# Last steps of a fused attention and feed-forward kernel: one block, down blocks grown a step earlier, a deferred output projection by halves, products split by bank

## The chip, the cores and the metric

The kernel runs on one core of a Trainium2 chip. The metric is device time in microseconds (us) of one execution. TensorE (PE) multiplies and transposes into the eight PSUM banks, ScalarE (ACT) and VectorE (DVE) move and split what it made, GpSimd (POOL) does small elementwise work, SyncE (SP) issues the DMAs. Each engine runs its own program in order; semaphores tie them together.

## The reference

32 batches of 128 tokens with 256 features, two layers in a row:

```
Q, K, V = x_norm @ Wq.T, ctx @ Wk.T, ctx @ Wv.T      # 16 heads of 16
scores  = Q K^T / 4 - slope[h] * (query_pos - key_pos), masked
e       = exp(scores - max);  attn = e / (1 + sum(e));  x = x + (attn @ V) @ Wo.T
h       = layernorm(x) @ W_exp + b_exp               # 1024 hidden features
h       = gelu(butterfly(h, up_weights) + up_bias)   # 10 stages of 2x2 mixes
y       = butterfly(h, down_weights) @ W_con + b_con + down_bias
out     = x + y
```

A butterfly stage pairs feature i with i + 2**stage and applies a 2x2 matrix to each pair. It is linear, so the kernel folds the butterflies into the two weight matrices.

## The kernel before

**Groups and steps.** The 32 batches are 8 groups of 4 (`G`, `GB`; 512 tokens). `step` is called for 11 steps, -2 to 8, on every engine; in a step up to four groups are at work: one has its score maxima taken (`maxima`), one is attended (`attend`), one projected (`project`), one has keys and values made (`value`). PE goes through turns `i` of a step: `score_half` (scores of one batch and one half of the heads into slot 0 = banks 0 and 1), `weigh` (with the values, bank 4), `turn_heads` and `turn_attn` (transposes of the weighed heads into bank 5 and of the attention into banks 6 and 7), `turn_max`. ACT takes exponentials out of slot 0 (`exp`), heads out of bank 4 (`take_heads`), and the high half of the attention (a value rounded to the matmul's type; DVE subtracts it from the exact one for the low half). A score waits until ACT has read the one before out of its bank. At the step's end PE makes the output projection of the attended group into slot 1 (banks 2 and 3), 12 matmuls for each half, and DVE adds it to `x_all` (L1019).

**Butterflies beside attention.** The last steps also fold the weights. Seven stages are block diagonal: DVE grows 128x128 blocks out of factors (`grow_blocks`, L892), the last three mix whole chunks (`mix_start` on ACT, then DVE or POOL). Step 6 ("up blocks") loads the up factors, grows the up blocks and multiplies them with W_exp (`exp_blocks`). Its last DMA loads the down factors. Step 7 ("up mixes") mixes; at its end PE scores half 0 of group 7 ahead, makes the output projection of group 6, and DVE grows the down blocks. Step 8 ("products") attends group 7 and makes five products through slot 1 at turns 0, 1, 3, 5, 7 (`PRODUCT_TURNS`): product 0 transposes the down blocks, 1 and 2 multiply with W_con, 3 and 4 transpose the up weights. ACT copies the 1024 columns of a product as one instruction (`take_product`, L770), DVE subtracts them for the low half (L909), a turn later. Then come the transposes of group 0's normalised tokens (`turn_ffn_tokens`, L373), the last attention turn, and the last output projection, which waits until product 4 is out of slot 1.

**Feed-forward stage.** It stands in a second `nc.Block()`, behind a barrier of all engines. For each group and hidden chunk `c` PE does `up` (six matmuls into one of four `HB` banks 2, 3, 6, 7; L1367), ACT takes GELU twice (L1318 in full, L1319 rounded), DVE the low half (L1333), and PE, two chunks later (`LAG`), `down` (12 matmuls into banks 4 and 5; L1379). POOL prepares x plus the biases (L1299), DVE adds (L1340), SP stores.

**Order.** Nothing is scheduled by a planner: the order on each engine is the program's. The code of the steps from 1 on stands twice for PE, once without and once with mask matmuls; a register chooses at run time, and the masked copy is jumped over.

## Time and profile before

| what | value |
|---|---|
| median of 3 runs | 505.62 us (505.28 to 510.02) |
| the profiled execution, its span | 509.96 us, 508.1 us |
| PE, DVE, ACT, POOL busy | 457.7, 314.9, 286.6, 185.8 us |
| chain that ended last | PE, L1379 18% and L1367 17% of the span, followed back to 316.69 us |
| mean granted clock of TensorE | 0.968 |

Steps -2 to 6 end at about 251.5 us, step 7 at 280.7, step 8 at 316.0, and the feed-forward stage runs from 316.69 to the end. Busy times say how much an engine had to do, not what the span waits for: that is in the chain and in the idle time ahead of an instruction.

### The profile page before, as it was taken

The numbers are of one execution on the slowest core, as the hardware profiler recorded it, in microseconds if no ns is written. First come the engines' busy times: TensorE is split into PE (matmuls) and PEld (weight loads), VectorE is DVE, ScalarE is ACT, GpSimd is POOL, SyncE is SP. The second block draws the span as 40 slices with busy tenths as digits, with TensorE's granted clock in tenths as the row PEclk, the third lists the DMA queues.
The fourth block names the chain that finished last, engine by engine and source line by source line (L and its number), as shares of the span: only waits on it lengthen the run. The fifth ranks groups of instructions, "written<-read, shape, count | busy, mean of one in ns | idle before, by whom it ended". The sixth has DMA issues, their size and how long they took to land. (4 is left out here: it accounts for less than half of the span.)

```text
span 508.1 us, 11114 instructions
## 1 busy us (share of the span) xinstructions
PE 457.7 (90%) x4208; PEld 386.3 (76%) x4208; DVE 314.9 (62%) x644; ACT 286.6 (56%) x533; POOL 185.8 (37%) x323
## 2 busy tenths in 40 slices
PE   0849869999999999998988796999999999999996
PEld 0646647978878797886866565899999999998995
DVE  5857749686896968679397354435455464446342
ACT  2433246677776877766595653555645455555451
POOL 4244325177585867734085320203031120303010
PEclk9978979999999999999997998999999999999999
DMA  8789797978759494868800000001101010101011
GB/s 252 254 250 238 231 225 237 273 225 219 219 173 242 135 243 140 219 198 280 229 5 5 0 3 3 1 1 41 41 0 41 0 41 0 41 0 41 1 41 43
DMA packets 28927, 61.36 MB, mean 121 GB/s; under 512 B 5090, under 2 KB 22242, under 8 KB 25314
## 3 DMA queue, kind: packets, MB, share of 16 engines
q1 hardware_dynamic: 28884, 60.77, 41.7%
q8 instruction: 29, 0.48, 0.4%
q14 instruction: 14, 0.11, 0.1%
HBM read 42.80 MB, written 17.56 MB: 119 GB/s over the span
## 5 line engine op out<-in xcount | busy, mean ns | idle before, releaser
L1379 PEld LDWEIGHTS psum<-attend_mem,attend_mem 128*128 128x128 f32 x768 | 97.9, 191 | 3.3
L1379 PE MATMUL psum<-attend_mem,attend_mem 128*128 128x256 f32 x768 | 100.2, 283 | 0.0
L1333 DVE TENSOR_TENSOR attend_mem<-odd_stack_mem,attend_mem 128x512 fp32r<-128x512 f32 x64 | 48.3, 755 | 83.3 <-ACT attend_mem L1319 83.3
L1367 PE MATMUL psum<-project_mem,value_mem 128*128 128x512 f32 x384 | 96.3, 392 | 1.4 <-PEq L473 1.4
L1318 ACT ACTIVATE odd_stack_mem<-psum,hid_bias 128x512 f32<-128x512 f32 x64 | 44.1, 690 | 86.7 <-PE psum L1367 85.2
L847 DVE TENSOR_REDUCE neg_max<-psum 128x4 f32<-128x512 f32 x128 | 81.3, 679 | 16.8 <-PE psum L1046 16.3
L1367 PEld LDWEIGHTS psum<-project_mem,value_mem 128*128 128x128 f32 x384 | 69.0, 189 | 13.8 <-issue 1.6
L1299 POOL TENSOR_TENSOR odd_stack_mem<-x_all,bias_sum 128x1024 f32<-128x1024 f32 x8 | 19.2, 2400 | 155.1 <-DMA out_x<-odd_stack_mem 134.4
L700 ACT ACTIVATE exps_mem<-psum 128x512 f32<-128x512 f32 x128 | 69.0, 594 | 5.7 <-PE psum L1046 5.7
L628 POOL TENSOR_TENSOR project_mem<-project_mem,project_mem 128x512 bf16<-128x512 f32 x32 | 37.6, 1186 | 29.8 <-ACT project_mem L740 29.8
L1046 PE MATMUL psum<-odd_stack_mem,odd_stack_mem 102*128 102x128 bf16 (+1 forms) x512 | 42.5, 223 | 6.3 <-DMA odd_stack_mem<-pos_scr 3.1
L1046 PE MATMUL psum<-attend_mem,attend_mem 102*128 102x128 bf16 (+1 forms) x512 | 43.1, 221 | 3.0 <-DVE project_mem L872 1.1
L1319 ACT ACTIVATE attend_mem<-psum,hid_bias 128x512 fp32r<-128x512 f32 x64 | 43.7, 682 | 0.0
L1046 PEld LDWEIGHTS psum<-odd_stack_mem,odd_stack_mem 102*128 102x128 bf16 (+1 forms) x512 | 31.2, 99 | 14.2 <-issue 3.6
L1046 PEld LDWEIGHTS psum<-attend_mem,attend_mem 102*128 102x128 bf16 (+1 forms) x512 | 31.4, 98 | 12.8 <-issue 6.9
L1105 PE MATMUL psum<-project_mem,project_mem 128*128 128x512 f32 x96 | 28.8, 457 | 3.0 <-DVE project_mem L983 3.0
L708 ACT ACTIVATE heads_t<-psum 128x512 f32<-128x512 f32 x32 | 19.2, 599 | 20.1 <-PE psum L1061 20.1
L654 POOL TENSOR_SCALAR down_x<-down_x,mixw 128x256 f32<-128x256 f32 x24 | 22.2, 932 | 19.3 <-ACT down_tmp L765 19.3
L352 DVE TENSOR_SCALAR project_mem<-x_all,mean_var,rstd 128x256 f32<-128x256 f32 (+1 forms) x64 | 27.4, 484 | 1.5 <-POOL rstd L362 1.5
L1105 PE MATMUL psum<-value_mem,project_mem 128*128 128x512 f32 x96 | 27.3, 425 | 0.0
L1105 PEld LDWEIGHTS psum<-project_mem,project_mem 128*128 128x128 f32 x96 | 20.7, 223 | 8.1 <-DVE project_mem L983 3.7
L1133 PE MATMUL psum<-ident,project_mem 128*128 128x128 f32 x64 | 10.5, 317 | 18.0 <-DVE project_mem L352 17.3
(113 smaller groups left out, 756.0 us busy)
## 6 DMA issues: line engine op xcount, KB each, us to landing
part_scr<-project_mem SPq DMA_DIRECT2D x32, 384.0 KB, 4.0
attend_mem<-part_scr SPq DMA_DIRECT2D x16, 384.0 KB
odd_stack_mem<-part_scr SPq DMA_DIRECT2D x16, 384.0 KB
x_all<-in_x SPq DMA_DIRECT2D x8, 512.0 KB, 4.6
project_mem<-in_ctx_t SPq DMA_DIRECT2D x8, 512.0 KB, 6.3
attend_mem<-part_scr SPq DMA_DIRECT2D x16, 256.0 KB
odd_stack_mem<-part_scr SPq DMA_DIRECT2D x16, 256.0 KB
out_x<-odd_stack_mem SPq DMA_DIRECT2D x8, 512.0 KB, 2.8
```

The source lines that it names most:

```text
L352: last = nc.vector.tensor_scalar(xn[:, b, :], xg[:, b, :], mean_var[:, b, 0:1], rstd[:, b:b + 1], ALU.subtract, ALU.mult)
L628: nc.gpsimd.tensor_tensor(part(n, 2), rest[:, n % 2], part(n, 1), ALU.subtract)\
L654: nc.gpsimd.tensor_scalar(ends[o], ends[1], second[o], None, ALU.mult).then_inc(mix_scaled, 1)
L700: nc.scalar.activation(exps[i % 2][:, 4 * q:4 * q + 4, :].rearrange("p h n -> p (h n)"), SLOT[0][:, q, :], ACT.Exp).then_inc(bank_free[0][ ...
L847: nc.vector.tensor_reduce(neg_max[:, n, b, 4 * q:4 * q + 4], SLOT[slot][:, q, :].rearrange("p (h n) -> p h n", n=P), AX_X, ALU.max, negate ...
L1046: last = nc.tensor.matmul(dst[:, j * P:(j + 1) * P], keep[0:rows, s, h, tok], move[0:rows, s, h, tok], start=(not with_masks and j == 0), ...
L1105: last = nc.tensor.matmul(dst, l, r_, start=(first_in_bank and i == 0), stop=(i == len(terms) - 1), skip_group_check=True)
L1318: nc.scalar.activation(gf[:, buf], HB[buf], ACT.Gelu, bias=hid_bias[:, c:c + 1])
L1319: nc.scalar.activation(gh[:, buf], HB[buf], ACT.Gelu, bias=hid_bias[:, c:c + 1])\
L1333: nc.vector.tensor_tensor(gl[:, buf], gf[:, buf], gh[:, buf].bitcast(F32), ALU.subtract)\
L1367: last = nc.tensor.matmul(HB[c % HID_BUFS], w[:, k, cols], t[:, k, :], start=(n == 0), stop=(n == 5))
L1379: last = nc.tensor.matmul(Y[b // 2][:, (b % 2) * DM:(b % 2 + 1) * DM], t[:, c % HID_BUFS, tok], w[:, c, :], start=(c == 0 and i == 0 and b ...
```

## The change

It does these things:

- The feed-forward stage moves into the same block; its banks become 4 to 7 for `HB` and 2 and 3 for the sums. ACT runs one GELU on a single column (`table_ready`) ahead of the first hidden chunk. POOL's first residual waits for the last additions to x.
- The down blocks get a tensor of their own (`down_block`) and are grown in step 6, behind the attention's low halves and ahead of the output additions. The down factors' DMA moves ahead of the stack loads of the second half.
- Group 6's output projection moves out of step 7 into turns 1 and 2 of step 8, a half each, with its last attention turn, the copy of that half on ACT and the subtraction on DVE at turn 0. Score half 0 of group 7 moves to turn 9 of step 7.
- Products come at turns 2, 3, 4, 6, 7; their banks are copied, subtracted and released one by one; DVE subtracts in the same turn and ahead of its mix.
- The feed-forward transposes come one turn earlier. Up chunks 0 and 1 of group 0 (`first_up`) go ahead of the last output projection, which is followed by the rest of group 0; ACT and DVE take the tokens ahead of the attention's halves.

```diff
-         factors, _, block1, _, wet, pre, block0, _, up_tmp) = region(
+         factors, _, block1, _, wet, pre, block0, down_block, _, up_tmp) = region(
...
-             ((HC, DM + 1), F32), ((HC, P), F32)],
+             ((HC, DM + 1), F32), ((HC, P), F32), ((HC, P), F32)],
             [((3, GT, 2), F32), ((UP_TMP, DM + 1), F32)])
-        blocks = [block0, block1]
+        blocks = [[block0, block1], [down_block, block1]]
...
-        PRODUCT_TURNS = (0, 1, 3, 5, 7)
+        PRODUCT_TURNS, OUTPUT_TURNS = (2, 3, 4, 6, 7), (1, 2)
...
+        HB = [PV, TURN, *PAIR_BANK]
+        Y = [psum[:, 2 + c, :] for c in range(2)]
...
+        def before(g):
+
+            return Group(g.n - 1, g.start - 1, 0)
+
+        def all_attended(eng, c):
+
+            last_group = Group(G - 1, G - 1, 0)
+            eng.wait_ge(bank_free[1][c], use(1, "output", last_group) + 1)
+
...
                         sp.dma_start(down_x[:], w_con).then_inc(wc_in, 16)
+                    if butterfly == "up blocks":
+                        sp.wait_ge(grow, BLOCK_STAGES - 1)
+                        sp.dma_start(factors[:], down_factors).then_inc(factors_in, 16)
                     if value:
...
-                    if butterfly == "up blocks":
-                        sp.wait_ge(grow, BLOCK_STAGES - 1)
-                        sp.dma_start(factors[:], down_factors).then_inc(factors_in, 16)
...
                 opening(step)
                 pipeline(pool, step)
+
+                pool.wait_ge(bias_ready, 1)
+                pool.wait_ge(h_full, 1)
+                for c in range(2):
+                    all_attended(pool, c)
+                residual(0)
+                with pool.Fori(1, G) as g:
...
-                    act.wait_ge(made_full, n + 1)
-                    nc.scalar.activation(made_pieces[n][0], SLOT[1].rearrange("p a n -> p (a n)"), ACT.Copy)\
-                        .then_inc(made_high, 1)
+                    for q in range(2):
+                        act.wait_ge(made_full, 2 * n + q + 1)
+                        half = slice(q * GT, (q + 1) * GT)
+                        nc.scalar.activation(made_pieces[n][0][:, half], SLOT[1][:, q, :], ACT.Copy).then_inc(made_high, 1)
 
...
+                        if butterfly == "products" and i == 0:
+                            attn_high("up mixes", before(attend), 1)
...
-                    if attend:
-                        for c in range(2):
-                            act.wait_ge(pair_full[c], at(pair_table, "attn", attend) + 1)
-                            nc.scalar.activation(attn_parts(butterfly)[0][:, c, :], PAIR_BANK[c], ACT.Copy).then_inc(a_high, 1)
                     if butterfly == "products":
                         take_ffn_tokens(act, 0)
+                    if attend:
+                        for c in range(1 if butterfly == "up mixes" else 2):
+                            attn_high(butterfly, attend, c)
                     if project:
 
...
                 opening(step)
                 pipeline(act, step)
+
+                act.wait_ge(bias_ready, 2)
+                nc.scalar.activation(table_ready[:], neg_half[:, 0:1], ACT.Gelu)
+                with act.Fori(0, G - 1) as g:
...
                         dve.wait_ge(factors_in, 16 * (d + 1))
-                        if d == 1:
-                            dve.wait_ge(pre_full, HC // 2)
...
 
-                    dve.wait_ge(made_high, n + 1)
                     high, low = made_pieces[n]
-                    nc.vector.tensor_tensor(low, SLOT[1].rearrange("p a n -> p (a n)"), high.bitcast(F32), ALU.subtract)\
-                        .then_inc(made_free, 1)
+                    for q in range(2):
+                        dve.wait_ge(made_high, 2 * n + q + 1)
+                        half = slice(q * GT, (q + 1) * GT)
+                        nc.vector.tensor_tensor(low[:, half], SLOT[1][:, q, :], high[:, half].bitcast(F32), ALU.subtract)\
+                            .then_inc(made_free, 1)
+
+                def attn_low(butterfly, g, c):
+
+                    high, low = attn_parts(butterfly)
+                    dve.wait_ge(a_high, 2 * g.n + c + 1)
+                    nc.vector.tensor_tensor(low[:, c, :], PAIR_BANK[c], high[:, c, :].bitcast(F32),
+                                            ALU.subtract).then_inc(pair_free[c], 1)
+
+                def add_output(g, halves=range(2)):
+
+                    for c in halves:
+                        bank_is_full(dve, 1, "output", g, c)
+                        xg = x_all[:, bass.ds(GB * g.n + 2 * c, 2), :].rearrange("p b n -> p (b n)")
+                        nc.vector.tensor_tensor(xg, SLOT[1][:, c, :], xg, ALU.add).then_inc(bank_free[1][c], 1)
 
                 def split_weight(w):
...
+                        if butterfly == "products" and i == 0:
+                            attn_low("up mixes", before(attend), 1)
+                        if butterfly == "products" and i in OUTPUT_TURNS:
+                            add_output(before(attend), (OUTPUT_TURNS.index(i),))
+                        if butterfly == "products" and i in PRODUCT_TURNS[1:]:
+                            split_product_low(PRODUCT_TURNS.index(i))
                         mix_dve(butterfly, maxima, i)
                         if butterfly == "up blocks":
                             for k in {3: (1, 2, 3), 4: (4, 5), 5: (6,)}.get(i, ()):
...
                             nc.vector.tensor_tensor(hid_bias[:], pre[:, :, DM], upb[:], ALU.add).then_inc(bias_ready, 1)
-                        if butterfly == "products" and i - 1 in PRODUCT_TURNS[1:]:
-                            split_product_low(PRODUCT_TURNS.index(i - 1))
...
                         normalise(attend, GB - 1)
-                        high, low = attn_parts(butterfly)
-                        for c in range(2):
-                            dve.wait_ge(a_high, 2 * attend.n + c + 1)
-                            nc.vector.tensor_tensor(low[:, c, :], PAIR_BANK[c], high[:, c, :].bitcast(F32),
-                                                    ALU.subtract).then_inc(pair_free[c], 1)
-                    if butterfly == "up mixes":
+                    if butterfly == "products":
+
+                        split_ffn_tokens(dve, 0)
+                    if attend:
+                        for c in range(1 if butterfly == "up mixes" else 2):
+                            attn_low(butterfly, attend, c)
+                    if butterfly == "up blocks":
                         for k in range(1, BLOCK_STAGES):
                             grow_blocks(1, k)
-                    if butterfly == "products":
-
-                        split_product_low(UP_TURNED[1])
-                        split_ffn_tokens(dve, 0)
                     if project:
                         dve.wait_ge(ctx_high, 2 * project.n + 2)
...
                             split_weight(3)
-                    if attend:
-                        for c in range(2):
-                            bank_is_full(dve, 1, "output", attend, c)
-                            xg = x_all[:, bass.ds(GB * attend.n + 2 * c, 2), :].rearrange("p b n -> p (b n)")
-                            nc.vector.tensor_tensor(xg, SLOT[1][:, c, :], xg, ALU.add).then_inc(bank_free[1][c], 1)
...
+                    if attend and i in (4, 6, 8, 10) and not (maxima and maxima.n == G - 1 and i == 10):
                         turn_attn(attend, i // 2 - 2)
 
...
-                    if n == BLOCKS_TURNED:
-                        pe.wait_ge(bank_free[1][1], use(1, "output", g))
-                        pe.wait_ge(grow, 2 * (BLOCK_STAGES - 1))
...
-                    else:
-                        pe.wait_ge(made_free, n - 1)
+                def make_product(n):
+
                     if n == UP_TURNED[0]:
                         mixed(pe, "up mixes", 2 * N_PAIR, N_PAIR - 1)
                     for q in range(2):
+                        if n == BLOCKS_TURNED:
+                            pe.wait_ge(bank_free[1][q], use(1, "output", Group(G - 1, G - 1, 0)))
+                            pe.wait_ge(grow, 2 * (BLOCK_STAGES - 1))
+                        elif n == DOWN_MADE[0]:
+                            pe.wait_ge(made_high, 2)
+                        else:
+                            pe.wait_ge(made_free, 2 * (n - 2) + q + 1)
                         for j in range(2 if n in DOWN_MADE else 4):
                             if n in UP_TURNED:
                                 k = n - UP_TURNED[0]
...
+                        last.then_inc(made_full, 1)
+
+                def output(butterfly, g, c):
+
+                    tokens_product("output", g, c, *attn_parts(butterfly), 3)
...
+                        if butterfly == "up mixes" and i == 2 * GB + 1:
+                            pe.wait_ge(max_in[0], 32 * G)
+                            score_half(0, use(0, "exp", maxima), maxima, 0, SCORE_ROWS_M, True, with_masks)
...
-                        if butterfly == "products" and i == 2 * GB + 1:
+                        if attend and 1 <= i <= 2 * GB:
+                            weigh(attend, i - 1)
+                        if butterfly == "products" and i == 2 * GB:
                             pe.wait_ge(bank_free[0][1], use(0, "exp", attend) + 2 * GB)
                             turn_ffn_tokens(pe, 0)
-                        if attend and 1 <= i <= 2 * GB:
-                            weigh(attend, i - 1)
...
+                        if butterfly == "products" and i == 0:
+                            turn_attn(before(attend), GB - 1)
+                        if butterfly == "products" and i in OUTPUT_TURNS:
+                            c = OUTPUT_TURNS.index(i)
+                            for m in range(2):
+                                pe.wait_ge(pair_free[m], at(pair_table, "attn", before(attend)) + 1)
+                            output("up mixes", before(attend), c)
                         if butterfly == "products" and i in PRODUCT_TURNS:
-                            make_product(attend, PRODUCT_TURNS.index(i))
+                            make_product(PRODUCT_TURNS.index(i))
...
                     if butterfly == "up mixes":
-                        pe.wait_ge(max_in[0], 32 * G)
-                        score_half(0, use(0, "exp", maxima), maxima, 0, SCORE_ROWS_M, True, with_masks)
                         turn_max(maxima, GB - 1)
-                    if attend:
-                        if butterfly == "products":
-                            pe.wait_ge(made_free, 4)
+                    if butterfly == "products":
+                        first_up()
+                    if attend and butterfly != "up mixes":
                         for c in range(2):
                             pe.wait_ge(pair_free[c], at(pair_table, "attn", attend) + 1)
                         for c in range(2):
-                            tokens_product("output", attend, c, *attn_parts(butterfly), 3)
+                            if butterfly == "products":
+                                pe.wait_ge(made_free, 2 * (UP_TURNED[1] - 1) + c + 1)
+                            output(butterfly, attend, c)
                             if butterfly == "up blocks" and c == 0:
                                 exp_blocks(attend, 3)
...
+                def first_up():
+
+                    for c in range(2):
+                        pe.wait_ge(t_free[c], 1)
+                    pe.wait_ge(made_free, 2 * UP_TURNED[1])
+                    for c in range(LAG):
+                        up(0, c)
...
-                def group_ffn(g, ahead):
-                    for c in range(2):
-                        pe.wait_ge(t_free[c], g + 1)
-                    for c in range(HC):
+                def group_ffn(g, ahead, begin=0):
+                    if begin == 0:
+                        for c in range(2):
+                            pe.wait_ge(t_free[c], g + 1)
+                    for c in range(begin, HC):
                         up(g, c)
+                        if begin and c == LAG:
+                            for n in range(2):
+                                all_attended(pe, n)
                         if c >= LAG and c < HC - 1:
                             down(g, c - LAG)
...
+                group_ffn(0, True, LAG)
+                with pe.Fori(1, G - 1) as g:
                     group_ffn(g, True)
                 group_ffn(G - 1, False)
```

Functions that the diff moves without a change (`hidden`, `finish`, `residual`, the store loop) are left out.

## Rows read from the trace of the kernel before

**Rows 1.** The chain of waits in order of time: start us, us, what
```profile
316.69 4.36 PE psum L1367 x18
...
498.94 4.32 PE psum L1379 x36
```

**Rows 2.** Busy time by stretch: its us, each engine, PEclk, DMA share, GB/s
```profile
251.50:316.69 65.19, 51.82 (x601) 39.70 (x599) 40.42 (x86) 38.95 (x81) 25.53 (x47) 0.90 0.03 12
```

**Rows 3.** The same view, cut finer; PE, PEld, DVE, ACT, POOL
```profile
272.50:275.20 2.70, 1.30 (x11) 0.91 (x11) 2.07 (x6) 1.35 (x3) 0.96 (x6) 0.76 0.02 5
275.20:280.70 5.50, 5.43 (x24) 5.20 (x24) 3.53 (x7) 1.17 (x4) 0.00 (x0) 0.50 0.03 7
...
285.70:291.10 5.40, 3.07 (x53) 1.91 (x50) 2.03 (x4) 5.05 (x10) 3.10 (x5) 0.99 0.00 0
291.10:294.70 3.60, 3.56 (x11) 2.78 (x12) 2.42 (x11) 0.00 (x0) 3.43 (x6) 0.54 0.02 5
...
308.10:310.66 2.56, 0.02 (x2) 0.00 (x1) 2.00 (x4) 1.57 (x3) 0.00 (x0) 1.00 0.00 0
310.66:315.30 4.64, 4.62 (x24) 4.42 (x24) 1.83 (x3) 0.00 (x0) 0.00 (x0) 0.63 0.02 4
315.30:316.69 1.39, 0.01 (x1) 0.04 (x1) 0.69 (x1) 0.24 (x1) 0.37 (x1) 1.00 0.04 12
```

**Rows 4.** Busy time of L1105 alone, step 5's output projection: PE, PEld, PEclk
```profile
217.52:220.40 2.88, 2.88 (x25) 2.82 (x23) 1.00 0.71 171
```

**Rows 5.** Instructions in order of time: start us, us, engine, line, what
```profile
282.45 0.61 PE L1046 MATMUL psum<-odd_stack_mem,odd_stack_mem 105*128 105x128 bf16 x8
...
282.99 0.65 PE L1061 MATMUL psum<-exps_mem,values 128*32 128x128 f32 x16
283.57 1.08 ACT L700 ACTIVATE exps_mem<-psum 128x512 f32<-128x512 f32 x2
...
283.73 1.99 PE L1193 MATMUL psum<-down_x,project_mem 128*128 128x256 f32 x8
284.53 0.92 ACT L765 ACTIVATE project_mem<-project_mem,mixw 128x257 f32<-128x257 f32 x2
...
287.63 0.62 ACT L708 ACTIVATE heads_t<-psum 128x512 f32<-128x512 f32 x1
...
298.48 1.09 PE L1186 MATMUL psum<-ident,project_mem 128*128 128x128 f32 x8
...
307.20 0.42 DVE L862 TENSOR_TENSOR attn<-psum,recip 128x256 f32<-128x256 f32 x1
...
307.68 0.44 PE L1082 MATMUL psum<-ident,attn 128*128 128x128 f32 x2
...
308.65 1.08 ACT L380 ACTIVATE project_mem<-psum 128x512 fp32r<-128x512 f32 x2
...
316.45 1.28 ACT L1318 ACT_TABLE_LOAD   x1 [6.72 <-PEq L473]
```

**Rows 6.** The same view, steps 6 and 7: stacks, growth, additions, score 4
```profile
241.21 0.55 SPq L519 DMA_DIRECT2D odd_stack_mem<-part_scr  x1
...
245.86 1.29 DVE L990 TENSOR_TENSOR exps_mem<-psum,exps_mem 128x512 fp32r<-128x512 f32 x2 [1.64 <-ACT exps_mem L814]
...
251.83 0.69 DVE L1019 TENSOR_TENSOR x_all<-psum,x_all 128x512 f32<-128x512 f32 x1 [1.60 <-PE psum L1105]
...
260.81 0.40 PE L1046 MATMUL psum<-attend_mem,attend_mem 105*128 105x128 bf16 x4
...
275.31 3.00 DVE L892 TENSOR_TENSOR project_mem<-project_mem,project_mem 128x64 f32<-128x64 f32 x5
```

**Rows 7.** DMA issues of 240 to 260 us: count, KB each, us to landing
```profile
project_mem<-in_down_factors SPq DMA_DIRECT2D x1, 1016.0 KB, 5.7
```

**Rows 8.** DMA queues, 315 to 317 us: packets, MB, share of 16 engines
```profile
q8 instruction: 1, 0.02, 3.0%
```

150 lines of the change are left out of this document (67 added, 83 removed).

## The prediction

> **What bounds the kernel now.** The chain of waits, read back from the last instruction, is TensorE alone from 316.69 us on, in the up and down products of the feed-forward stage [rows 1]. The eight groups leave no gap there, and the change takes no matmul out of them. The stretches of the span come next: the two steps and the hand-over ahead of the feed-forward stage, 251.5 to 316.69 us, hold 51.8 us of TensorE work in 65.2 us, and the mean granted clock is 0.90 [rows 2]. Cut finer [rows 3], one sees four kinds of loss: TensorE idle (1.4 of 2.7 us at 272.5, 2.3 of 5.4 us at 285.7, all 2.56 us at 308.1, all 1.39 us at 315.3), and three stretches in which dense work runs at a granted clock of 0.50, 0.54 and 0.63. An output projection of 24 matmuls takes 2.88 us at clock 1.00 [rows 4] and 5.43 and 4.62 us in those stretches; eight products take 1.99 us [rows 5] against 3.56. Half clock (1.2 instead of 2.4 GHz) costs 2.6 + 1.6 + 1.7 = 5.9 us. Each such stretch stands behind one in which TensorE was poorly used. So the time is lost in the order of work around the last step, and whatever brings the first down product forward from 321.05 us brings the end forward by as much.
>
> **The walk through the new order.** Both kernels are alike up to the fourth turn of the heads in "up mixes", which ends at 272.4. Durations are those of [rows 5], at full clock, with semaphores at nothing (the rows show under 0.1 us).
>
> Opening. Score half 0 of group 7 now stands ahead of the last turns: 0.6, to 273.0. The turn of the maxima waits for GpSimd's split as before (its last part ends at 273.5) and ends at 273.9, the deferred attention turn (0.44) at 274.3. ScalarE does the exponentials (1.08, to 274.1), the row copy, then the high half of the attention at 275.0; VectorE subtracts 0.68, to 275.7. TensorE covers that with score 1 and weighing 0 (0.6 each) to 275.6. Output half 0 (1.44) ends at 277.15; score 2 and weighing 1, 278.35; output half 1, 279.8. VectorE adds each half (0.69) behind it. Product 0 by banks: its first bank needs only half 0's addition, the second starts at 280.5 and ends at 281.05. In the kernel before, product 0 ends at 282.6 and neither score 1 nor 2 nor weighing 0 nor 1 was done.
>
> Middle. Each turn is score, a turn of heads or attention, weighing (1.6 to 1.8 us) plus its product: turn 3 with product 1 (1.99) to 284.85; turn 4 with product 2 to 288.45; turn 5 without one to 290.25; turn 6 with 1.09 to 292.95; turn 7 with 1.09 to 295.85. What must keep up: ScalarE has 1.08 for exponentials, 0.92 for a mix start, 0.62 for heads and two copies of about 0.56 (1.08 for two) for a product. Turn 3 is its fullest: exponentials from 281.65, mix to 283.65, product 1's banks to 285.4. VectorE's halves end at 285.0 and 286.05, just ahead of product 2 at 286.45. Before, VectorE sat behind a mix in program order and subtracted 1024 columns as one piece; TensorE waited for it ahead of the eight products of 291.1. Two half copies cost ScalarE about what one of 1024 columns did, the halves cost VectorE a little more; both stay hidden as long as these margins of 0.4 us hold.
>
> End. Weighing 7 to 296.45, the feed-forward transposes (1.09) to 297.5, attention turn to 297.9, heads to 298.5. VectorE normalises (0.9 in three instructions, the last of 0.42), TensorE turns it to 299.8; VectorE's two low halves of the tokens (1.29, as two such subtractions in [rows 6]) end at 300.7. They stand last in its queue before anything TensorE wants: the normalisation of x and product 4's halves precede them, and end by 298.0. At 300.7 up 0 and up 1 start; 12 of the 18 matmuls that took 4.36 [rows 1] are 2.9, to 303.6. The attention's two halves on ScalarE (to 300.5) and VectorE (to 302.0) lie beside them, so the output projection follows at once: 2.88, to 306.5. Up 2 (1.45) ends at 307.95; meanwhile VectorE adds the last output half (0.69) and makes the first low hidden half (0.69), to 307.9. Down 0 starts at about 308.0, instead of 321.05: **13.0 us** earlier. The barrier, its hand-over and the wait of 2.56 us at 308.1 are inside this sum.
>
> **What is taken off it.** Half clock: the sum is at full clock, though the opening still has TensorE at some 60% between 270.8 and 275.7, and just there the clock fell before. Bounds: 0 (it stays up) and 5.9 (all three stretches come back). I take 2.6, the nearest row, for the same place, and nothing for the other two, as turns 3 to 7 are dense and the two up products replace the long idle piece. Jump: after the step's code TensorE must pass over the code for masked input. Between 315 and 317 one instruction packet of 0.02 MB comes in [rows 8], around a gap of 1.39 us that the last addition and the barrier cover in part [rows 3]. Now the jump lies between the output projection and up 2 with nothing beside it: 0 to 1.4, I take 1.0, as 0.7 us of the gap came behind the addition. The Trainium skill, Runtime: NRT & Kernel Launch, section Instruction fetch mechanics, has it that a taken branch outside the engine's window stops it until the page has come; by that rule the whole 1.4 would be due and the sum 0.4 us smaller.
>
> **Moves at no cost, and their covers.** The load of the down factors (1016 KB, 5.7 us to landing [rows 7]) goes from the end of SyncE's work in "up blocks", where it was issued at 248.7 (275.1 is where its data was used), to 241.7, ahead of eight stack loads for group 7 (the first issued at 241.21 [rows 6]) and one move of maxima. The 5.7 us were measured behind such stacks, so I take the same: landed at 247.4. The stacks' second half comes up to 5.7 us later, at most near 256; it and the moved maxima are first read by score 4, at 260.8 [rows 6]. VectorE is free at 247.15 (the two subtractions of 245.86), grows from 247.4 for 3.2 us (3.00 and one of 0.18) to 250.6 and adds output half 0 until 251.3; half 1 is added at 251.83 as now [rows 6]. Its room is 0.5 us: if the factors land after 247.9, each microsecond goes into the start of "up mixes". Growing leaves 275.1, where it covered nothing that TensorE wanted. GELU's table load (1.28 [rows 5]) runs from 300.5 to 301.8, ahead of up 0's end at 302.1: hidden; without that cover at most 1.3. GpSimd's residual (2.4 us) waits for the last addition and is wanted only 20 us later. The feed-forward groups keep instructions, order and waits; other banks for the same tiles: nothing, as no row sets these banks apart; if one group took 1 us more, all eight would cost 8.
>
> **Sum.** 13.0 - 2.6 - 1.0 = 9.4 us. This is against the profiled execution: 509.96 to 500.6, span 508.1 to 498.7. The median of the runs, 505.62, lies 4.3 lower and the three runs scatter from 505.28 to 510.02; I take the same 9.4 off the median: **496.2 us**. If the 4.3 us of scatter are half clock in these very stretches, the median gains less (up to 4.3, to 500.5).
>
> **Rivals.**
> (A) *Forecast*, 0.62: 492.5 to 499.5.
> (B) *Nothing comes off*, 0.14: the clock stays up and the jump costs nothing; 13.0, 492.6 us, and 491 if the opening's waits are shorter too. For: from 274.3 on TensorE waits nowhere over 0.2 us in the walk. Against: the mean clock is 0.76 from 272.5 to 275.2 [rows 3] after the poor use that both orders share.
> (C) *ScalarE sets the last step*, 0.21: a score may follow only when the exponentials of the one before are out of the bank, and turn 3 leaves 0.4 us. If TensorE keeps the 2.3 us of idling of 285.7 to 291.1 and the 1.6 of half clock that follow it, the gain is 9.4 - 3.9 = 5.5: 500.1 us, on either side of the 1% bound. For: ScalarE was busy 5.05 of 5.4 us there [rows 3]. Against: it was so because two mixes and a product fell together, and they are now apart.
> (D) *Slower*, 0.03: the factors, first in the queue, reach SBUF so late that VectorE holds both output additions of "up blocks", and with them the slot of the next maxima scores. Loss = landing minus 247.9. It decides from a landing at 257.3 on, where the gain of 9.4 is eaten; a landing at 262.4, 21 us behind its issue, gives 510.7, 1% slower. For: the additions stand behind the growth in VectorE's order. Against: 5.7 us to landing in a queue as full.
> That nothing changes in fact: the wait of 2.56 us and the barrier are gone by construction, so this is no case beyond C.
>
> **From cases to numbers.** About 1% (5.06 us) is what a measurement of this kernel can tell from no change; the bound is 500.56. Faster: all of A and B and 0.08 of C, 0.84; within 1%: the other 0.13 of C; slower: D, 0.03. Range: B's far end, 491, to C with 1.5 us of scatter, 501.5.
>
> **What the profile after would show.** First down product at 311.6 (321.05 less 9.4), within 308 to 315; last group's products still 23.4 us apart. Right: no idling above 0.5 us between 276 and 298 on TensorE, one stretch of half clock within 273 to 282, an instruction packet and a gap near 1 us between the last output projection and up 2. For C: waits of score instructions for the exponentials of over 0.5 us in turns 3 to 6. For D: growing that ends later than 251.1 and scores waiting for additions at 252. Wrong would be: half clock in the feed-forward stage, or a loss at the jump above 1.4.

## The result, and the profile after

The changed kernel takes **502.41 us** (median of 20 runs, 499.84 to 506.35), the kernel before 505.55 us (20 runs, 504.37 to 510.02). The ratio is 0.9918 with an interval of 0.9898 to 0.9939: the gain is real and about 0.8%, a third of the 9.4 us forecast, and the time lies 0.9 us beyond the forecast range. The profiled execution took 503.83 us with a span of 502.1 us, 6.0 us less than the one before. One run of the kernel before in a later set took 641 us at a mean granted clock of 0.657 and is left out of every comparison.

The signs named in advance came in part. The first down product starts at 312.27 us, 0.7 behind the 311.6 forecast; this is luck in part, as the working out below shows. TensorE waits nowhere more than 0.44 us from 278 to 301 us, as forecast. But there are two gaps, together 2.4 us, where one near 1 us was expected, the half clock stands in another place, and the groups are 23.56 us apart instead of 23.40.

The chain of waits now ends as before in the up and down products. The stretches of the span show the last step. The columns are those of [rows 3], and the stretches answer to those there:

```profile
251.50:257.00 5.50, 3.78 (x42) 3.19 (x41) 5.33 (x10) 2.12 (x5) 0.00 (x0) 1.00 0.66 156
257.00:262.00 5.00, 4.57 (x60) 3.24 (x58) 4.02 (x8) 4.17 (x10) 3.46 (x4) 0.56 0.04 8
...
275.30:281.00 5.70, 4.36 (x51) 3.48 (x52) 3.03 (x7) 4.91 (x12) 2.46 (x8) 1.00 0.04 9
281.00:287.00 6.00, 5.65 (x77) 4.76 (x76) 3.42 (x8) 4.92 (x11) 3.06 (x4) 1.00 0.00 0
287.00:293.00 6.00, 6.00 (x62) 4.86 (x54) 3.36 (x12) 5.06 (x11) 4.50 (x6) 1.00 0.01 3
293.00:299.00 6.00, 5.82 (x92) 4.44 (x94) 3.69 (x11) 4.95 (x10) 0.00 (x0) 1.00 0.01 3
...
307.00:311.00 4.00, 2.62 (x22) 2.42 (x21) 2.26 (x4) 0.85 (x2) 0.71 (x1) 1.00 0.02 4
311.00:316.00 5.00, 3.96 (x23) 3.31 (x23) 4.78 (x10) 1.27 (x2) 2.41 (x2) 1.00 0.03 7
```

Between 281 and 299 us TensorE is busy for 17.5 of 18 us at full clock, where [rows 3] showed a stretch at 3.07 of 5.40 and one at a clock of 0.54. Two things are wrong around this good piece. Between 251.5 and 257 TensorE lacks 1.7 us, and half clock follows (0.56). At the end, 307 to 316 us, it lacks 2.4 us.

TensorE in order of time names both (the first line is the first maxima scores of "up mixes", the others are around up 2 and down 0; a bracket gives the idle time ahead and what ended it):

```profile
255.46 0.90 PE L1143 MATMUL psum<-odd_stack_mem,odd_stack_mem 102*128 102x128 bf16 x8 [1.59 <-DVE x_all L982]
...
309.11 0.28 PE L1202 MATMUL psum<-w_ol,exps_mem 128*128 128x256 f32 x1
310.77 1.66 PE L1391 MATMUL psum<-project_mem,value_mem 128*128 128x512 f32 x6 [1.38 <-issue]
312.27 0.39 PE L1411 MATMUL psum<-attend_mem,attend_mem 128*128 128x256 f32 x2
313.70 1.45 PE L1411 MATMUL psum<-attend_mem,attend_mem 128*128 128x256 f32 x10 [1.04 <-issue]
```

And VectorE in the first of those places, with the load of the down factors that it waits for, which answers to [rows 7]:

```profile
251.49 0.19 DVE L948 TENSOR_TENSOR project_mem<-project_mem 128x32 f32<-128x32 f32 x1 [2.74 <-DMA project_mem<-in_down_factors]
251.72 3.00 DVE L948 TENSOR_TENSOR project_mem<-project_mem,project_mem 128x64 f32<-128x64 f32 x5
254.63 1.28 DVE L982 TENSOR_TENSOR x_all<-psum,x_all 128x512 f32<-128x512 f32 x2
...
project_mem<-in_down_factors SPq DMA_DIRECT2D x1, 1016.0 KB, 8.5
```

The load took 8.5 us from issue to landing, not 5.7, and everything behind the growth of the blocks came late.

**A ledger by sections.** Every run below is read with the same four marks on TensorE: (A) start to the fourth turn of the maxima in "up blocks"; (B) from there to the first such turn in "up mixes"; (C) to the fourth one in "up mixes"; (D) to up 3 of group 0, which holds the last step; (E) to the end. In us, of the profiled executions:

| kernel | A | B | C | D | E | span |
|---|---|---|---|---|---|---|
| before, first profile | 241.27 | 11.64 | 18.12 | 51.29 | 185.78 | 508.1 |
| before, second profile | 240.26 | 11.58 | 18.13 | 47.71 | 185.72 | 503.4 |
| after, first profile | 242.87 | 13.43 | 19.01 | 39.67 | 187.12 | 502.1 |
| after, second profile | 242.35 | 12.74 | 18.13 | 39.97 | 187.11 | 500.3 |
| after, third profile | 240.59 | 11.90 | 18.13 | 41.26 | 187.02 | 498.9 |

A is the same code in all kernels, and over the 20 profiles of this study it scatters from 239.5 to 242.9 us. In the first two profiles after, B is 1.2 to 1.8 us longer, D 7.7 to 11.6 us shorter, E 1.3 to 1.4 us longer; the third shows how far one execution is from the next. The ledger raises five questions: why is D so different in the two profiles of before; what are the two gaps in D; what does the late load cost; why does E, which the change was to leave alone, take longer; and is A's 1 to 2 us scatter.

### The profile page after: what moved, and what is told of

It reads as the page before. It is cut to its first block, busy times and chain, and to the rows that moved or that the text cites. A ratio compares the mean times of both kernels' runs of the same rounds, so it can differ in the third digit from the quotient of the medians.

```text
span 502.1 us, 11099 instructions
## 1 busy us (share of the span) xinstructions
PE 453.4 (90%) x4208; PEld 382.6 (76%) x4208; DVE 319.7 (64%) x648; ACT 280.8 (56%) x533; POOL 186.5 (37%) x323
## 4 chain that ended last, share of the span: by engine, by line
PE 70%; DVE 10%; DMA 8%; SPq 4%; issue 3%; POOL 2%; ACT 2%; DVEq 0%; POOLq 0%; ACTq 0%
PE psum L1411 18%; PE psum L1391 18%; PE psum L1202 13%; PE psum L1143 8%; PE psum L1158 5%; SPq L531 3%; DVE neg_max L905 2%; DMA attend_mem<-pos_scr 2%; DMA part_scr<-project_mem 2%; PE psum L1168 2%; DMA project_mem<-in_down_factors 2%; DMA odd_stack_mem<-pos_scr 2%; PE psum L1179 2%; PE psum L1230 1%; PE psum L374 1%
## 5 line engine op out<-in xcount | busy, mean ns | idle before, releaser
L1095 DVE TENSOR_TENSOR attend_mem<-odd_stack_mem,attend_mem 128x512 fp32r<-128x512 f32 x64 | 51.9, 813 | 78.5 <-ACT attend_mem L881 78.5
L1391 PE MATMUL psum<-project_mem,value_mem 128*128 128x512 f32 x384 | 98.0, 396 | 2.2 <-issue 1.4
L1143 PE MATMUL psum<-attend_mem,attend_mem 102*128 102x128 bf16 (+1 forms) x512 | 44.4, 227 | 2.6 <-DVE project_mem L930 1.1
L1143 PEld LDWEIGHTS psum<-attend_mem,attend_mem 102*128 102x128 bf16 (+1 forms) x512 | 32.7, 101 | 12.9 <-issue 7.9
L1202 PE MATMUL psum<-value_mem,value_mem 128*128 128x256 f32 x192 | 26.5, 289 | 0.0
```

What stands on the lines that cost most here:

```text
L1095: nc.vector.tensor_tensor(gl[:, buf], gf[:, buf], gh[:, buf].bitcast(F32), ALU.subtract)\
L1143: last = nc.tensor.matmul(dst[:, j * P:(j + 1) * P], keep[0:rows, s, h, tok], move[0:rows, s, h, tok], start=(not with_masks and j == 0), ...
L1202: last = nc.tensor.matmul(dst, l, r_, start=(first_in_bank and i == 0), stop=(i == len(terms) - 1), skip_group_check=True)
L1391: last = nc.tensor.matmul(HB[c % HID_BUFS], w[:, k, cols], t[:, k, :], start=(n == 0), stop=(n == 5))
```

## Experiments

**The two kernels again.** Both ran once more on another chip (before 505.70 us, after 501.96 us, 3.7 us apart, ratio 0.9919, 0.9891 to 0.9946). What was expected of the kernel before: 

> The kernel before once more, for the trace of a second execution. Theory S (scatter): the first profiled execution, 509.96 us, lay 4.4 us over its median of 505.55, and the losses that I read there (half clock ahead of the feed-forward stage, 5.9 us in three stretches) are partly this one execution's. Expected then: a time near 505.5 and less than 4 us of half clock between 272 us and 316 us. Rival: all three stretches of half clock are there again, and the 4.4 us lie in the first 80 us, which both kernels share.

What was expected of the changed kernel: 

> The changed kernel again, the mark for the kernels of this call. Both theories: 0.992 of before, within 0.003. The step 'up blocks' should show VectorE waiting for the down factors for over 2 us once more if the late landing (8.5 us after issue) is no accident of one execution.

The stretches of that second profile of before, cut as in [rows 3]:

```profile
275.20:280.70 5.50, 4.21 (x51) 3.63 (x49) 3.96 (x7) 1.18 (x3) 0.00 (x0) 1.00 0.01 2
...
291.10:294.70 3.60, 3.36 (x52) 2.38 (x53) 2.15 (x5) 2.51 (x6) 1.26 (x2) 1.00 0.00 0
...
305.00:310.00 5.00, 3.96 (x20) 3.97 (x21) 2.87 (x4) 0.10 (x1) 0.00 (x0) 0.66 0.02 3
```

Two of the three stretches of half clock on which the forecast stood are not there; only the one of the last output projection is. The time, 505.21 us, and the 1.7 us of half clock are as the theory of scatter has them. The same program has these stretches in some executions and not in others. Of 72 further runs of the kernel before on five chips, 55 took 504.0 to 507.2 us with a mean clock of 0.973 to 0.986, and 17 took 508.1 to 510.2 us, all but one at 0.967 or 0.968, the clock of the first profile. The profile that the forecast read was of this rarer, longer kind. Against the commoner one D was 47.71 us long, and only 7.7 us came off. The changed kernel's second profile shows the late load again: VectorE waited 2.11 us for it.

### The jump

```diff
-                with pe.If(any_masked < 1):
-                    pipeline(pe, partial(step, False), 1)
-                with pe.Else():
+                with pe.If(any_masked > 0):
                     pipeline(pe, partial(step, True), 1)
+                with pe.Else():
+                    pipeline(pe, partial(step, False), 1)
```

In the changed kernel: 

> Changed kernel, the two copies of the steps' code for TensorE in the other order: the masked copy first, the unmasked one second, so that the far jump is taken at the start of step 1 and the code of the feed-forward stage follows directly on the last step. Theory J (the jump costs 1.4 us between the output projection and up 2, and another 1.0 us in down 0): the gaps of 1.38 and 1.04 us go, 1.5 to 2.5 us faster than the changed kernel, with a gap of up to 1.4 us at the start of step 1 that lies beside the waits for data there. Rival: the gaps are no instruction fetch of the jump and stay, or the same loss comes at step 1; then within 0.7 us of the changed kernel.

Measured 498.57 us, ratio 0.9859 (0.9821 to 0.9897), 3.4 us under the changed kernel of the same chip, more than the 1.5 to 2.5 expected; the two gaps account for 2.8 of it. D is 38.52 instead of 39.97, although its up 0 and up 1 ran partly at half clock this time (1.5 us). TensorE at the same place:

```profile
305.81 0.28 PE L1202 MATMUL psum<-w_ol,exps_mem 128*128 128x256 f32 x1
305.93 1.55 PE L1391 MATMUL psum<-project_mem,value_mem 128*128 128x512 f32 x6
307.57 1.67 PE L1411 MATMUL psum<-attend_mem,attend_mem 128*128 128x256 f32 x12
```

Both gaps are gone, the one ahead of up 2 and the one inside down 0. So both belonged to the jump past the code for masked input. The Trainium skill, Runtime: NRT & Kernel Launch, section Instruction fetch mechanics, says that a taken branch out of the window stops the engine until the page has come; the first gap agrees with it, at 1.38 us. That the second is the next page is not shown; shown is that it goes with the jump.

The jump itself is not gone: it now stands at the start of step 1. There TensorE's first scores, first in the third profile of the changed kernel, then with the branches swapped:

```profile
65.46 0.91 PE L1143 MATMUL psum<-attend_mem,attend_mem 105*128 105x128 bf16 x8 [1.08 <-DVE project_mem L930]
69.57 1.04 PE L1143 MATMUL psum<-odd_stack_mem,odd_stack_mem 102*128 102x128 bf16 x8 [3.20 <-DMA odd_stack_mem<-pos_scr]
```

```profile
68.52 1.01 PE L1143 MATMUL psum<-attend_mem,attend_mem 105*128 105x128 bf16 x8 [4.37 <-issue]
69.71 1.04 PE L1143 MATMUL psum<-odd_stack_mem,odd_stack_mem 102*128 102x128 bf16 x8 [0.17 <-DMA odd_stack_mem<-pos_scr]
```

The first scores come 3 us later, but the second ones wait for a load in either kernel and come at the same time. All nine profiles with swapped branches have this longer gap (2.65 to 5.18 us against 1.07 to 1.09), and their A, 239.5 to 242.4 us, is not longer than that of the others.

The same edit in the kernel before: 

> The kernel before with the two branches in the other order (code for masked input first), so that the code of unmasked input runs straight on into what follows it. In the changed kernel this took 2.6 us of idling from TensorE and 3.4 us from the median. Theory that the jump costs TensorE only what its cover doesn't hide, and that here the last addition and the barrier cover it: the gap of about 1.4 us ahead of the feed-forward stage shrinks by 0.5 to 1.0 us, median 504.7 to 505.2. Rival, a jump costs its full price wherever it stands: 502.5 to 503.5 us, and the order of the branches alone gives the kernel before as much as the whole change has.

Measured 506.87 us, ratio 1.0015 (0.9975 to 1.0054): no change that can be told, and neither expectation was met, as the gap did not shrink at all. Its TensorE ahead of the feed-forward stage:

```profile
314.53 0.28 PE L1105 MATMUL psum<-w_ol,exps_mem 128*128 128x256 f32 x1
...
314.85 0.69 DVE L1019 TENSOR_TENSOR x_all<-psum,x_all 128x512 f32<-128x512 f32 x1 [1.56 <-PE psum L1105]
...
316.22 1.17 PE L1367 MATMUL psum<-project_mem,value_mem 128*128 128x512 f32 x4 [1.40 <-PEq L473]
```

The gap of 1.40 us is there without any jump at this place, as long as in both profiles of the kernel before. It is the last addition and the barrier, and the jump was hidden under them; the forecast took 1.0 us of that gap for the jump. Taking the barrier away uncovered the jump: 2.4 us in this profile, 2.8 in the next.

### The late factors

The second factor load left out, the down blocks grown from the up factors (so the output is not the reference's):

```diff
-                    if butterfly == "up blocks":
-                        sp.wait_ge(grow, BLOCK_STAGES - 1)
-                        sp.dma_start(factors[:], down_factors).then_inc(factors_in, 16)
```

> Changed kernel without the second load: the down blocks are grown from the up factors (the load of the down factors is left out). Theory F: of the shortfall, about 2.7 us is the late landing of the down factors (the growth ends at 254.7 us, TensorE waits 1.6 us for the additions and half clock follows for about 1 us): 2 to 3.5 us faster than the changed kernel. Rival: the growth itself, 3.2 us on VectorE in that place, is what delays the additions; then it stays within 1 us of the changed kernel.

Measured 500.99 us, ratio 0.9897 (0.9863 to 0.9932). That is 1.0 us under the changed kernel of the same chip, where 2 to 3.5 us were expected and the rival had "within 1 us": by its median this run does not decide. Its trace does. B is 11.65, as long as before, with the growth and its 3.2 us of VectorE still in it. So the growth is free and the whole cost in B is the waiting for the load. The expectation was too large because it took the first profile for the rule. In the eight profiles with the load at the changed kernel's place, the factors landed 6.7 to 8.6 us behind the mark that ends A, and B is that time plus 4.8 us, but never under 11.64: 0 to 1.8 us of loss, 0.65 on average.

Then the load put ahead, between the query and the key stacks of half 0, in the kernel with the branches swapped:

```diff
+                        if between and half == 0 and side == 0:
+                            sp.wait_ge(grow, BLOCK_STAGES - 1)
+                            sp.dma_start(factors[:], down_factors).then_inc(factors_in, 16)
```

(The load at the old place, ahead of half 1's stacks, goes.) 

> Swapped kernel with the down factors' load issued still earlier, between the query stack and the key stack of the first half, about 3 us sooner. Theory F (the landing sets the growth, which lay in front of the additions): growth ends before 251, no wait of TensorE for the additions, and 0.2 to 1.6 us less than c1_swap, as its own wait there was between nothing and 1.6 us from execution to execution. Rival: the key stack of the first half now lands late, TensorE waits for it at the start of 'up mixes' and it is 1 to 3 us slower.

Measured 498.07 us, ratio 0.9839 (0.9798 to 0.9880), against 0.9859 for the swap alone; B is 11.53 instead of 11.80. VectorE there:

```profile
246.59 1.29 DVE L974 TENSOR_TENSOR exps_mem<-psum,exps_mem 128x512 fp32r<-128x512 f32 x2 [1.62 <-ACT exps_mem L752]
247.80 0.18 DVE L948 TENSOR_TENSOR project_mem<-project_mem 128x32 f32<-128x32 f32 x1
```

No wait is left ahead of the growth, though this load takes 8.2 us as well: it is issued 3.4 us sooner in its step. In the eight executions with the load at the changed kernel's place it took 6.2 to 8.5 us, in five with the early place 7.1 to 8.8, and in six at its old place in the kernel before and its variants 5.7 to 9.0. The 5.7 us of [rows 7] were the shortest of all nineteen. The gain in medians, 0.5 us, is inside their intervals; what is shown is the wait.

### The feed-forward groups

A group took 23.40 us before. In both profiles after it takes 23.56, eight of them 1.3 us. The turns of the tokens for the next group, second profile after:

```profile
373.06 1.03 PE L374 MATMUL psum<-ident,project_mem 128*128 128x128 f32 x8
396.62 1.03 PE L374 MATMUL psum<-ident,project_mem 128*128 128x128 f32 x8
420.18 1.03 PE L374 MATMUL psum<-ident,project_mem 128*128 128x128 f32 x8
```

Costliest groups, from 325 to 480 us, up products, before (second profile), then the same line after:

```profile
L1367 PE MATMUL psum<-project_mem,value_mem 128*128 128x512 f32 x318 | 79.5, 392 | 0.0
```

```profile
L1391 PE MATMUL psum<-project_mem,value_mem 128*128 128x512 f32 x314 | 80.0, 395 | 0.0
```

The up matmuls are 3 ns longer each, and 48 of them in a group make 0.14 of the 0.16 us. The down matmuls stay at 283 to 284. Three suspects were taken one at a time. Banks, in the kernel before (`HB` in 4 to 7, `Y` in 2 and 3): 

> The kernel before with the changed kernel's banks in the feed-forward stage (hidden 4 to 7, sums 2 and 3), nothing else. Theory B (banks): groups of 23.56 us, 1.3 us slower than before, 1.0025. Theory L (layout): groups of 23.40 us, 1.000.

Measured 505.91 us, ratio 1.0004 (0.9975 to 1.0034), groups of 23.40: banks are out. The four bytes of `table_ready`, moved to the end of SBUF in the kernel with the branches swapped: 

> Swapped kernel (c1_swap) with the one-column tensor table_ready allocated last instead of ahead of the big tensors. In the changed kernel each feed-forward group takes 23.56 us instead of 23.40, as six up matmuls take 1.41 instead of 1.39 us. Theory L (layout): the 4 byte shift of all that is allocated behind table_ready slows the reads; then groups of 23.40 us and 1.3 us less than c1_swap, 0.983 of before. Rival B (banks): the hidden banks are now 4 to 7 and the sums 2 and 3, which this kernel keeps; then still 23.56 us and the time of c1_swap.

Measured 498.92 us, ratio 0.9865 (0.9821 to 0.9908), groups of 23.56: out too. Then 64 bytes. `down_block` makes the region `project_mem` grow from 10240 to 10256 words a partition, and what is allocated behind it, the up weights first, moves by 64 bytes. In the kernel before, 16 unused words: 

```diff
-            [((GB, DM), F32), tokens, tokens, ..., *[weight] * 4],
+            [((GB, DM), F32), tokens, tokens, ..., *[weight] * 4, ((16,), F32)],
```

> The kernel before, with sixteen unused words (64 bytes a partition) added to the memory region of the products and the feed-forward tiles, as the added block buffer of the changed kernel adds them; everything that is placed behind that region moves by 64 bytes and no instruction changes. Theory that the place of the tiles in SBUF makes the feed-forward groups 23.56 us long instead of 23.40: they are 23.56 here, the feed-forward stage takes 187.0 us instead of 185.75 and the median rises by 1.3 us (about 507.0). Theory that the form of the code (one block, a loop from 1 instead of 0) does it: groups of 23.40 us and 505.7 us.

Measured 507.57 us, ratio 1.0035 (0.9995 to 1.0075), and in its trace what the ratio is too wide to say:

```profile
L1367 PE MATMUL psum<-project_mem,value_mem 128*128 128x512 f32 x313 | 79.8, 395 | 0.0
```

The groups are 23.56 us, E is 187.09: not one instruction changed, and the kernel before has the longer groups. With the 16 words behind `value_mem`, so that the up weights stay and the down weights, hidden tiles and `odd_stack_mem` move: 

> The kernel before with sixteen unused words between value_mem and attend_mem: the up weights (w1) stay where they are, the down weights, the hidden tiles and the tiles of odd_stack_mem move by 64 bytes. With the words ahead of value_mem, where w1 moved too, the up matmuls rose from 392 to 395 ns on average and the groups from 23.40 to 23.56 us. Theory that w1's place does it: here groups of 23.40 us. Theory that the other tiles' place does it (hidden tiles, which VectorE writes while TensorE reads): 23.56 us and the whole 1.35 us.

Measured 505.52 us, ratio 0.9981 (0.9942 to 1.0020); up matmuls 393 ns, groups 23.37, E 185.62. So it is the place of the up weights, in `value_mem`. Whether it counts by itself or by its distance from the tokens in `project_mem`, which never moved, no run separates. The remedy on the changed kernel alone, 512 bytes instead of 64 (`((128,), F32)` in the same place, `table_ready` last): 

> The changed kernel itself (old order of the branches, factors behind the query and key stacks), with nothing changed but the place of tiles in SBUF: 112 words more in the region of the products, table_ready last, so that what stands behind the region lies 512 bytes further on than in the kernel before, and not 64. Theory of place: groups of 23.40 us instead of 23.56, feed-forward stage 1.35 us shorter, median about 501.0 against 502.4. Rival, place helps only together with the other two edits: groups of 23.56 us, 502.4 us.

Measured 498.83 us (4 runs), ratio 0.9857 (0.9783 to 0.9932), groups of 23.40, E 185.73: E's 1.4 us are back. The median fell by more, about 3 us, and so the place might cost in the opening too. Both kernels ran once more beside each other. The changed one: 

> The changed kernel a third time. Its opening (start to the fourth turn of the maxima in "up blocks", the same code in all kernels) was 242.9 and 242.4 us in its two profiles, 240.3 to 241.6 in those of before. Theory that this is scatter of executions between 60 and 75 us, where the transfers set the pace: an opening anywhere from 240 to 243 us, median 502 to 502.5. Theory that the tiles that lie 64 bytes further on slow the opening too: 242 to 243 us once more.

With 512 bytes: 

> The changed kernel with 512 bytes instead of 64, beside the changed kernel in the same rounds on one chip. Earlier four runs gave 498.8 us against 501.96 and 502.41 elsewhere, though the feed-forward groups give back 1.35 us alone. Theory of scatter: difference to the changed kernel 1.0 to 2.0 us, opening 240 to 243 us. Theory that place costs in the opening too: difference 2.5 to 4 us, opening under 241.

Measured 500.76 us (ratio 0.9908, 0.9876 to 0.9939) and 498.58 us (0.9861, 0.9835 to 0.9886), 2.2 us apart and thus between the two expectations. The openings are 240.59 us with 64 bytes and 241.51 with 512, the wrong way round for a cost of the place in the opening. What the place is shown to cost is in E, 187.02 against 185.78. Over all profiles A is 241.5 us on average in the eleven with the shift of 64 bytes and 240.8 in the nine others, each group spread over 2 us and more; a cost of some tenths in the opening is not excluded.

With 256 bytes, swap and early factors: 

> The changed kernel with the branches in the other order and early factors, everything behind the region 256 bytes further on than in the kernel before (512 bytes gave groups of 23.40 us and 495.3 us, 64 bytes 23.56 us and 498.1 us). If it is the 64 bytes that cost (a boundary of 128 or 256 bytes is enough): groups of 23.40 us and 495.5 to 496.5 us. If 512 bytes are needed: 23.56 us and 497 to 498 us.

Measured 496.55 us, ratio 0.9799 (0.9727 to 0.9872), groups of 23.40, E 185.78: 256 bytes are enough. With 512 bytes, swap and early factors: 

> The changed kernel with the branches in the other order and the factors of the down blocks loaded between the query and the key stacks (498.07 us, section of the last step 38.57, groups of 23.56), and 128 unused words in that region with the small table_ready tile last, so that the tiles behind the region move on by 512 bytes in all. Theory of place in SBUF: groups back at 23.40 us, feed-forward stage 185.75 instead of 187.05, 496.8 us. Theory of the code's form: groups stay at 23.56 us and the time at 498.1.

Measured **495.32 us** (4 runs, 493.73 to 495.64), ratio 0.9776 (0.9711 to 0.9840). The ledger of that execution is A 239.53, B 11.53, C 18.12, D 37.02, E 185.70: all three losses are gone, and its D has no half clock. Its median is 5.4 to 7.1 us under those of the change as made (500.76 to 502.41), with the same work and, but for the place of one load, in the same order. These medians are of different chips, and that of the last kernel is of four runs. TensorE through its last step and into the feed-forward stage:

```profile
272.00:277.00 5.00, 4.56 (x67) 3.87 (x67) 2.33 (x5) 4.71 (x11) 1.43 (x2) 1.00 0.02 4
277.00:282.00 5.00, 4.65 (x50) 3.93 (x50) 3.79 (x14) 4.01 (x9) 1.64 (x3) 1.00 0.01 3
...
292.00:297.00 5.00, 3.52 (x40) 2.68 (x38) 4.86 (x14) 3.61 (x8) 0.00 (x0) 1.00 0.00 0
297.00:302.00 5.00, 4.66 (x28) 4.18 (x29) 1.62 (x4) 4.20 (x7) 0.00 (x0) 1.00 0.00 0
302.00:307.00 5.00, 4.92 (x33) 4.21 (x32) 4.25 (x4) 1.26 (x2) 2.68 (x1) 1.00 0.01 3
```

What idling is left is at 292 to 297: the last attention turn waits 1.0 us for VectorE's normalisation, up 0 0.8 us for the low half of the tokens.

### What carried the gain in D

Three parts were undone, the first in the kernel with the branches swapped (D 38.52), the other two in the one with early factors too (D 38.57). All of the three have the swap, so no jump in D.

The first two up products behind the last output projection instead of ahead of it (`first_up()` moved down nine lines): 

> Swapped kernel with up 0 and up 1 of group 0 behind the last output projection instead of ahead of it (this part undone alone). Walk theory: the projection then waits for VectorE's low halves of the attention, 1.3 us behind the tokens' halves, and the table load still ends in time: 1.3 to 2 us slower than c1_swap. Rival: the projection finds its operands as early and nothing changes, within 0.5 us.

Measured 500.50 us, ratio 0.9893 (0.9848 to 0.9938), 1.6 us over the swapped kernel of the same chip (498.92, with `table_ready` last). D is 38.53, and the swapped kernel's is 38.52; but this agreement is chance. The swapped kernel had 1.5 us of half clock in D, and this one had none. At full clock all through, D of the kernel with the early up products is 37.02 (the last kernel above), so the late order costs 1.5 us, as the walk theory had it. Its waits:

```profile
301.26 0.48 PE L1202 MATMUL psum<-w_oh,exps_mem 128*128 128x256 f32 x2 [2.00 <-DVE exps_mem L974]
...
308.98 1.67 PE L1411 MATMUL psum<-attend_mem,attend_mem 128*128 128x256 f32 x12 [0.43 <-DVE attend_mem L1095]
```

The output projection waits 2.00 us for VectorE's low half of the attention, where the first up product waited 0.80 us, and the first down product 0.43 us more for its hidden half. The gain of the early order is not safe, though: eight of the thirteen profiles that have it show half clock in the up products, which gives about 1.5 us back.

Group 6's output projection back at the end of "up mixes":

```diff
-                        if butterfly == "products" and i in OUTPUT_TURNS:
-                            ...
-                            output("up mixes", before(attend), c)
...
-                    if attend and butterfly != "up mixes":
+                    if attend:
```

> The same changed kernel (branches in the other order, early factors, 498.07 us), but group 6's output projection and its last attention turn are put back at the end of "up mixes" instead of standing in turns 0 to 2 of the last step. If the deferral is what fills the last step's opening, the work that it took there (2.88 us of matmuls and the 0.44 us turn) stays in front, where TensorE waits for ScalarE's and VectorE's attention halves, and turns 0 to 2 wait for exponentials instead: the section from the fourth turn of "up mixes" to the first free up product grows from 38.57 by 1.5 to 4 us, with a stretch of half clock in it, 499.6 to 502 us. If the deferral is worth nothing (the gain is the early growth of the down blocks, the early first up products and the missing barrier), the section stays within 0.5 us and the time at 498.1.

Measured 500.37 us, ratio 0.9860 (0.9790 to 0.9929), D 41.79: 3.2 us longer, all of it ahead of the first up product. TensorE waits for the attention's halves, and the clock falls in the opening. The wait of 1.29 us ends 0.1 us behind VectorE's second low half. Half clock takes 1.75 of the 3.2 us, by the mean clocks of 0.82 and 0.83, and so need not come in every execution:

```profile
272.00:277.00 5.00, 3.43 (x20) 3.16 (x21) 2.20 (x4) 2.51 (x6) 0.41 (x3) 0.82 0.02 5
277.00:282.00 5.00, 4.99 (x65) 4.09 (x64) 1.48 (x3) 2.96 (x7) 0.99 (x2) 0.83 0.00 0
...
273.38 0.69 DVE L972 TENSOR_TENSOR value_mem<-psum,value_mem 128x512 fp32r<-128x512 f32 x1 [0.56 <-ACT value_mem L752]
...
274.17 0.47 PE L1196 MATMUL psum<-w_oh,value_mem 128*128 128x256 f32 x2 [1.29 <-issue]
```

Each product copied, subtracted and released as one piece of 1024 columns:

```diff
-                    for q in range(2):
-                        dve.wait_ge(made_high, 2 * n + q + 1)
-                        half = slice(q * GT, (q + 1) * GT)
-                        nc.vector.tensor_tensor(low[:, half], ...).then_inc(made_free, 1)
+                    dve.wait_ge(made_high, 2 * n + 2)
+                    nc.vector.tensor_tensor(low, ...).then_inc(made_free, 2)
```

(The copy in `take_product` likewise.) 

> The same changed kernel (branches in the other order, early factors, 498.07 us), with each of the five weight products copied, subtracted and released as one piece of 1024 columns instead of by banks; turns and order as they are. If the split by bank carries part of the gain, TensorE waits for the high copy and the subtraction of a whole product (about 0.9 and 1.3 us) ahead of products that follow within a turn or two: the last step's section grows from 38.57 by 1 to 2.5 us, about 499.5. If the order of the turns alone gives ScalarE and VectorE enough time, a split is hidden either way: section within 0.4 us, 498.1.

Measured 500.92 us, ratio 0.9875 (0.9808 to 0.9942), D 40.54. The first up product comes 3.5 us later (31.69 instead of 28.17 us from the mark), and 1.5 us of that are given back as this execution had no half clock in the up products. The waits that the split avoids:

```profile
288.24 1.99 PE L1287 MATMUL psum<-down_x,project_mem 128*128 128x256 f32 x8 [1.26 <-DVE attend_mem L964]
...
298.11 1.09 PE L1280 MATMUL psum<-ident,project_mem 128*128 128x128 f32 x8 [1.04 <-DVE value_mem L964]
```

So the deferral and the split are worth 3.2 and 3.5 us ahead of the first up product, and the early up products 1.5 us at full clock. The rest of D's gain, which holds the barrier and the earlier growth, was not undone piece by piece.

## Why the prediction was wrong

Two steps failed most: the gain of one profiled execution was taken off the median, and the price of the jump was read from a gap that was not the jump. The rest was smaller terms. The profiled pair first, since the sum was made against it: 6.0 us less span against 9.4.

- **The walk** was forecast at 13.0 us at full clock. D fell by 11.6 us with 2.4 us of jump in it, so the walk is worth 14.0: right in mechanism, 1.0 too small. The turns were summed with whole durations, but [rows 5] itself has the next matmuls 0.54 us behind the start of a score of 0.61; the last attention turn came 1.4 us sooner than walked. From the first up product to down 0 7.3 us were forecast, and 7.35 are measured in the last kernel, where neither a jump nor half clock is in between.
- **Half clock** was forecast at 2.6 us kept. None was in D, and 0.9 us came in C behind the late load, a place not named. The mechanism held in that the fall stood behind a stretch of poor use.
- **The jump** was mis-sized: 1.0 forecast with a bound of 1.4, 2.2 to 2.9 measured. The step that failed is the reading of the gap of 1.39 us as mostly jump. It was addition and barrier, and so it was no measure of a jump with no cover. "A loss at the jump above 1.4" was named as what would make the prediction wrong.
- **The factors** were forecast at nothing. The rule was right: loss = landing minus 247.9. A starts 1.6 us later in this profile, so the landing at 251.4 is 249.8 in the time of before, and the rule gives 1.9 us; B grew by 1.8. The landing was wrong: 5.7 us was a single row, and the kernel before and its variants, with the load at its old place, took 5.7 to 9.0 us in six executions. Rival D's mechanism happened, far from the point at which it decides.
- **The feed-forward groups** were forecast unchanged, "if one group took 1 us more, all eight would cost 8". One took 0.16 us more. The instructions and their order were compared, and so were the banks; where the tiles lie in SBUF was not.
- **The opening A** is 1.6 us longer in this profile, within the scatter of executions.

The sum for the pair: 14.0 - 2.4 - 1.8 - 0.9 - 1.3 - 1.6 = 6.0 us. That the first down product came 8.8 us sooner, near the 9.4 forecast, is luck in part: the reordering was worth more than walked and the clock stayed up in the last step, and this made up for the late load, its half clock and the longer opening.

**For a typical pair** the largest failure is another, a step which the prediction named and then did not take. It took the gain of the profiled execution off the median, although that execution lay 4.3 us over it; 3.6 us of that were half clock in D that the commoner execution has not. Take the second profile of before (503.4 us) and the third of after (498.9), both within 0.5 us of the medians of their chips: 4.5 us apart. The forecast's 9.4 lose 3.6 (D of before is 47.71 and not 51.29) and 1.5 at the jump (1.24 + 1.23 instead of 1.0), gain 1.0 from the walk and 1.1 from half clock (1.5, in the up products, instead of 2.6), and lose 0.3 in B, 1.3 in E and 0.3 in A: 9.4 - 3.6 - 1.5 + 1.0 + 1.1 - 0.3 - 1.3 - 0.3 = 4.5 us. The 3.6 are the largest term. The medians are 3.1, 3.7 and 4.4 us apart in the three sets; openings and half clock vary by more than the difference.

Rival C (ScalarE sets the last step) did not happen: no score in turns 3 to 6 waited 0.3 us or more for exponentials. Its time, 500.1 us, is nearer than the forecast's for other reasons.

## What to carry to other kernels

Before a forecast leans on a stretch of half clock, compare the profiled execution with the median of the runs: if it lies 4 us over, that stretch may be what it has and the median hasn't, and only a second profile tells. The same holds for two sections that agree to 0.01 us: compare their clocks first. When a barrier goes, ask what was hidden beneath it. Here it was a jump of 2.4 us, and putting the branch that is taken last moved it to a place where TensorE waits for a load anyway. And give a load that moves into a full queue the longest time to landing seen, not one sample. When an untouched loop gets slower, look at what an added tile moved: print the offsets in SBUF before and after, and try the weights that matmuls read at a shift of 256 bytes (64 cost time here, 256 and 512 did not, others were not tried).
